# Attention steps reordered and one addition moved to VectorE; first MLP chunk: one ternary tile and the block transposes moved

## The diff under test

In attention, for every batch:
- `rest` (rows += neg_diag * w2 * v_next) was a scaling on ScalarE and an addition on GpSimd; it is one scalar_tensor_tensor on VectorE.
- c_add, the sum of the taps, stands at the end of a step instead of before row_max; c_high and c_low follow one step later.
- the second half of y is read out at the end of step 3 instead of the start of step 4, on VectorE interleaved with the rest of that step's work.

In the first MLP chunk, ternary tile (1, 0) stands ahead of the last residual, and the block transposes for the next chunk stand at tiles 7 to 10 instead of 0 to 3. The diff, without the semaphore's declaration:

```diff
--- before.py
+++ after.py
@@ -54,7 +54,7 @@
 NWQ = 4
 LAG = 2
 Q = 32
-BLOCKS_AT = 0
+BLOCKS_AT = {True: 7, False: 0}
 TR_AT = 12
 LN_AT = 2
 
@@ -598,18 +597,21 @@
                 t = slice(c * XC, (c + 1) * XC)
                 act.copy(xT_hi[:, :, t], xT_raw[:, :, t]).then_inc(xhi_done, 1)
 
+            def y_high(b, h, e, last):
+                name = ("y", h, e)
+                wait_full(act, b, name, last)
+                act.activation(yT_hi[:, e, :], main_ps[main_use(name, last)[0]], ACT.Identity,
+                               bias=u_col[:, e:e + 1]).then_inc(yhi_done, 1)
+                if last:
+                    sum_abs(name)
+
             def batch(b, last):
                 for it in range(NT):
-                    if it % (NT // 2) == 0:
+                    if it == 0:
                         for e in range(KD):
-                            name = ("y", it // (NT // 2), e)
-                            wait_full(act, b, name, last)
-                            act.activation(yT_hi[:, e, :], main_ps[main_use(name, last)[0]], ACT.Identity,
-                                           bias=u_col[:, e:e + 1]).then_inc(yhi_done, 1)
-                            if last:
-                                sum_abs(name)
-                    c_high(b, it)
+                            y_high(b, 0, e, last)
                     if it >= 1:
+                        c_high(b, it - 1)
                         probs_hi(b, it - 1)
 
                     act.wait_ge(max_ready, b * NT + it + 1)
@@ -617,15 +619,19 @@
                     act.activation(probs[:, it % 2, 0:n], score_ps[it % 2][:, a:a + n], ACT.Exp,
                                    bias=neg_max[:, it:it + 1],
                                    accum_out=row_sum[:, it:it + 1]).then_inc(probs_ready, 1)
-                    if it >= 1:
-                        scale_diag(b, it - 1)
-                    if it >= 3:
-                        normalize(b, it - 3)
                     if last:
                         sum_abs(("exp", it))
+                    if it == NT // 2 - 1:
+
+                        for e in range(KD):
+                            if e == KD - 1:
+                                normalize(b, it - 3)
+                            y_high(b, 1, e, last)
+                    elif it >= 3:
+                        normalize(b, it - 3)
+                c_high(b, NT - 1)
                 if last:
                     probs_hi(b, NT - 1)
-                    scale_diag(b, NT - 1)
                     normalize(b, NT - 3)
 
                     for d in range(KD):
@@ -651,13 +656,6 @@
 
                 act.wait_ge(c_summed, b * NT + i + 1)
                 act.copy(c_hi[:, i, :], c_sum[:, i % 2, :]).then_inc(chi_done, 1)
-
-            def scale_diag(b, i):
-
-                act.wait_ge(tap_step, b * (3 * NT) + 3 * i + 3)
-                act.wait_ge(coef_ready, b * NT + i + 1)
-                act.activation(v_next[:, i % 4, :], v_next[:, i % 4, :], ACT.Copy,
-                               scale=neg_diag[:, i:i + 1]).then_inc(diag_scaled, 1)
 
             def normalize(b, i):
 
@@ -706,14 +704,6 @@
                 pool.tensor_tensor(v_prev[:, i % 4, :], v_prev[:, i % 4, :], v_next[:, i % 4, :], ALU.add).then_inc(
                     tap_step, 1)
 
-            def rest(b, i):
-
-
-                pool.wait_ge(diag_scaled, b * NT + i + 1)
-                pool.wait_ge(rows_loaded[i % 4], (b * (NT // 4) + i // 4 + 1) * 16)
-                pool.tensor_tensor(rows[:, i % 4, :], rows[:, i % 4, :], v_next[:, i % 4, :], ALU.add).then_inc(
-                    rest_ready, 1)
-
             def inv_std(b, i):
                 pool.wait_ge(stats_ready, b * NT + i + 1)
                 pool.tensor_tensor(var_eps[:, i:i + 1], mean_var[:, i, 1:2], pool_const[:, 0:1], ALU.add).then_inc(
@@ -728,10 +718,7 @@
                         inv_std(b, it - 3)
                     if it + 1 < NT:
                         taps_of(b, it + 1)
-                    if it >= 1:
-                        rest(b, it - 1)
                 inv_std(b, NT - 3)
-                rest(b, NT - 1)
                 inv_std(b, NT - 2)
                 inv_std(b, NT - 1)
                 if not last:
@@ -812,6 +799,14 @@
                 dve.tensor_tensor(c_lo[:, i, :], c_sum[:, i % 2, :], c_hi[:, i, :], ALU.subtract).then_inc(
                     c_ready, 1)
 
+            def rest(b, i):
+
+                dve.wait_ge(rows_loaded[i % 4], (b * (NT // 4) + i // 4 + 1) * 16)
+                dve.wait_ge(tap_step, b * (3 * NT) + 3 * i + 3)
+                dve.wait_ge(coef_ready, b * NT + i + 1)
+                dve.scalar_tensor_tensor(out=rows[:, i % 4, :], in0=v_next[:, i % 4, :], scalar=neg_diag[:, i:i + 1],
+                                         in1=rows[:, i % 4, :], op0=ALU.mult, op1=ALU.add).then_inc(rest_ready, 1)
+
             def residual(b, i, last):
 
                 s, _ = main_use(("av", i), last)
@@ -839,30 +834,41 @@
                                   ALU.subtract, ALU.mult).then_inc(x1_last_ready, 1)
 
             def batch(b, last):
+                for e in range(KD):
+                    y_low(b, 0, e, last)
                 for it in range(NT):
-                    if it % (NT // 2) == 0:
-                        for e in range(KD):
-                            y_low(b, it // (NT // 2), e, last)
                     if it + LEAD < NT:
                         v_out(b, it + LEAD, ("v", it + LEAD), b, last)
-                    c_add(b, it)
                     row_max(b, it)
                     if it == NT // 2 - 1:
 
                         probs_low(b, it - 1)
                         residual(b, it - 2, last)
+                        y_low(b, 1, 0, last)
                         row_scales(b, it - 1)
-                    elif it >= 1:
-                        row_scales(b, it - 1)
-                        probs_low(b, it - 1)
-                    c_low(b, it)
-                    if it >= 3:
+                        c_low(b, it - 1)
+                        y_low(b, 1, 1, last)
+                        rest(b, it - 1)
+                        y_low(b, 1, 2, last)
                         shift_of(b, it - 3)
-                    if it >= 2 and it != NT // 2 - 1:
-                        residual(b, it - 2, last)
+                        y_low(b, 1, 3, last)
+                    else:
+                        if it >= 1:
+                            row_scales(b, it - 1)
+                            probs_low(b, it - 1)
+                            c_low(b, it - 1)
+                        if it >= 2:
+                            residual(b, it - 2, last)
+                        if it >= 1:
+                            rest(b, it - 1)
+                        if it >= 3:
+                            shift_of(b, it - 3)
+                    c_add(b, it)
                 row_scales(b, NT - 1)
                 shift_of(b, NT - 3)
                 if last:
+                    c_low(b, NT - 1)
+                    rest(b, NT - 1)
                     residual(b, NT - 2, last)
                     probs_low(b, NT - 1)
                     thresholds()
@@ -873,12 +879,14 @@
                         dve.tensor_tensor(x1T_lo[:, 0, d, :], first_ps[d], x1T_hi[:, 0, d, :],
                                           ALU.subtract).then_inc(x1T_ready[d % 2], 1)
                     ternary(dve, 0, 1)
+                    ternary(dve, 1, 0)
                     residual(b, NT - 1, last)
                     ternary(dve, 0, 2)
-                    ternary(dve, 1, 0)
                 else:
+                    c_low(b, NT - 1)
                     for c in range(2):
                         split_x(b + 1, c)
+                    rest(b, NT - 1)
                     residual(b, NT - 2, last)
                     probs_low(b, NT - 1)
                     for i in range(LEAD):
@@ -1171,8 +1179,8 @@
                         statistics(c - 1, 1 - u, f - LN_AT)
                     if not first and 0 <= f - LN_AT - 1 < CT:
                         normalize(c - 1, 1 - u, f - LN_AT - 1)
-                    if not last and 0 <= f - BLOCKS_AT < CT:
-                        transpose_blocks(c + 1, f - BLOCKS_AT, first)
+                    if not last and 0 <= f - BLOCKS_AT[first] < CT:
+                        transpose_blocks(c + 1, f - BLOCKS_AT[first], first)
                     if not last and 0 <= f - TR_AT < KD:
                         low(c + 1, 1 - u, f - TR_AT)
                 for t in range(CT):
```

More of the change, by code:

```diff
@@ L298, in attention @@
         rows_loaded = sems("rows_loaded", 4)
-        diag_scaled = sem("diag_scaled")
         rest_ready = sem("rest_ready")
```

## The program it belongs to

```python
# x: (8, 1024, 512) f32
qkv = x @ W_qkv + b_qkv
q, k, v = jnp.split(qkv, 3, axis=-1)
scores = jnp.einsum('bid,bjd->bij', q, k) * (1.0 / np.sqrt(d))
A = jax.nn.softmax(jnp.where(mask, scores, -jnp.inf), axis=-1)   # mask: causal
C = w0 * v_prev + w1 * v + w2 * v_next      # v shifted by one row down and up
out = jnp.einsum('bij,bjc->bic', A, C) - diagA[:, :, None] * (w2 * v_next)
x = _layernorm(x + out)
h = jnp.einsum('bsd,fd->bsf', x, _ternary(W1)) + b1              # 512 -> 2048
h = jax.nn.gelu(h, approximate=False)
x = _layernorm(x + jnp.einsum('bsf,df->bsd', h, _ternary(W2)) + b2)
```

## Baseline

| what | value |
|---|---|
| time, median of 3 runs | 1821.1 us (1820.49 to 1821.99) |
| profiled execution, its own time | 1825.14 us |
| its span in the profile | 1823.1 us |
| granted TensorE clock, mean | 0.983 |
| attention, roughly | 0 to 871 us |
| landing of one block move x1T_raw<-x_blocks, median | 2.3 us |
| issue of the sixteen block moves of the first chunk | 10.96 us, from 903.61 us |

### One profiled run, no edit

One profiled execution on the slowest core, in us unless ns is written; L12 is line 12 of the kernel. 1 busy time (PEld: TensorE's weight loads), 2 busy tenths in 40 slices (PEclk: granted clock), 3 DMA queues, 4 the chain that ended last, 5 costly groups with the idle time before them and its releaser, 6 DMA issues.

```text
span 1823.1 us, 23692 instructions
## 1 busy us (share of the span) xinstructions
PE 1764.3 (97%) x8018; PEld 1465.8 (80%) x8018; DVE 1093.7 (60%) x2124; ACT 517.4 (28%) x855; POOL 647.4 (36%) x647
## 2 busy tenths in 40 slices
PE   9999999999999999989799999999999999999998
PEld 6787887878788887778688888888888888888886
DVE  3576566566576566556894556555665556555554
ACT  2242423333242423346122222221222212222221
POOL 1657557464757556454201202111111202112020
PEclk9999999999999999989999999999999999999999
DMA  6324242412324242447413331233213331233201
GB/s 207 102 65 150 69 149 64 144 58 92 126 63 155 69 148 65 138 145 242 148 32 93 93 69 38 77 92 92 46 52 86 92 92 23 69 92 92 69 1 46
DMA packets 209774, 170.70 MB, mean 94 GB/s; under 512 B 138576, under 2 KB 140880, under 8 KB 209232
## 3 DMA queue, kind: packets, MB, share of 16 engines
q1 hardware_dynamic: 209744, 170.33, 32.1%
HBM read 87.44 MB, written 33.55 MB: 66 GB/s over the span
## 4 chain that ended last, share of the span: by engine, by line
PE 85%; DVE 5%; POOL 5%; issue 2%; DMA 1%; ACT 1%; SPq 0%; POOLq 0%; DVEq 0%; ACTq 0%
PE psum L464 32%; PE psum L1043 25%; PE psum L1029 25%; PE psum L500 1%; POOL v_next L703 1%; POOL c_sum L698 1%; POOL v_prev L706 1%; POOL v_prev L700 1%; PE psum L574 1%; DVE c_lo L812 1%; DVE c_sum L807 1%; POOL rows L714 1%; DVE diag_junk L776 1%; DVE rows L820 0%; DVE bn L824 0%
## 5 line engine op out<-in xcount | busy, mean ns | idle before, releaser
L1043 PE MATMUL psum<-w2t,hid_hi 128*128 128x512 f32 x1024 | 399.9, 391 | 9.2 <-DVE hid_lo L1139 9.2
L1029 PE MATMUL psum<-x1T_hi,weights 128*128 128x512 f32 x1024 | 399.1, 390 | 0.9 <-issue 0.9
L1043 PE MATMUL psum<-w2t,hid_lo 128*128 128x512 f32 x1024 | 399.9, 391 | 0.0
L1029 PE MATMUL psum<-x1T_lo,weights 128*128 128x512 f32 x1024 | 398.7, 389 | 0.0
L1078 ACT ACTIVATE hid<-psum,b_col 128x512 f32<-128x512 f32 x256 | 176.6, 690 | 734.9 <-PE psum L1029 716.7
L1137 DVE CAST hid_hi<-hid 128x512 fp32r<-128x512 f32 x256 | 123.5, 482 | 348.5 <-ACT hid L1078 346.6
L1043 PEld LDWEIGHTS psum<-w2t,hid_hi 128*128 128x128 f32 x1024 | 192.7, 188 | 50.5 <-issue 10.7
L1029 PEld LDWEIGHTS psum<-x1T_hi,weights 128*128 128x128 f32 x1024 | 192.7, 188 | 41.6 <-issue 1.3
L1043 PEld LDWEIGHTS psum<-w2t,hid_lo 128*128 128x128 f32 x1024 | 193.0, 188 | 40.2
L1029 PEld LDWEIGHTS psum<-x1T_lo,weights 128*128 128x128 f32 x1024 | 192.7, 188 | 40.0
L1139 DVE TENSOR_TENSOR hid_lo<-hid,hid_hi 128x512 fp32r<-128x512 f32 x256 | 203.5, 795 | 8.8
(11 more groups left out here) (90 smaller groups left out, 2759.7 us busy)
## 6 DMA issues: line engine op xcount, KB each, us to landing
rows<-x_in SPq DMA_DIRECT2D x64, 256.0 KB, 2.9
x_scratch<-rows SPq DMA_DIRECT2D x64, 256.0 KB, 2.1
stage<-x_scratch SPq DMA_DIRECT2D x16, 1024.0 KB, 5.5
x_rows<-x_scratch SPq DMA_DIRECT2D x15, 1024.0 KB, 6.8
x1T_raw<-x_blocks SPq DMA_DIRECT2D x240, 64.0 KB, 2.3
out<-stage SPq DMA_DIRECT2D x15, 1024.0 KB, 8.6
v_prev<-v SPq DMA_DIRECT2D x64, 224.0 KB, 2.6
v_next<-v SPq DMA_DIRECT2D x64, 224.0 KB, 2.5
```

The costliest lines, as they stand in the source:

```text
L1029: mm = pe.matmul(main_ps[f % 2], w1t[:, d, f * P:(f + 1) * P], part[:, u, d, :], start=(d == 0 and part is x1T_hi), stop=(d == KD - 1 and ...
L1043: mm = pe.matmul(out_ps[t], part[:, f % 4, t * P:(t + 1) * P], w2t[:, f, :], start=(f == 0 and part is hid_hi), stop=(f == KF - 1 and part ...
```

## On the chip

Change in run time: -0.52%.

| what | before | after |
|---|---|---|
| time, median | 1821.99 us (5 runs, 1820.49 to 1825.37) | 1812.71 us (5 runs, 1811.78 to 1814.58) |
| ratio | | 0.9948, 95% interval 0.9933 to 0.9962 |
| profiled execution, its own time | 1825.14 us | 1811.78 us |
| its span | 1823.1 us | 1810.0 us |
| granted TensorE clock, mean | 0.983 | 0.992 |

The kernel became faster by 9.3 us (0.5%), not by the 39 us of the forecast. Attention gave 17.9 us in the profiled executions, the MLP took 4.8 us back.

The account below looks back on a forecast made before the run. The prediction took TensorE, busy 97% of the span, to bound the kernel. Attention 32 us plus MLP 9 us minus 2 us for late block moves gave 39 us: 1821 - 39 = 1782 us, between 1766 and 1806.

Parts of the forecast that it names:

- What bounds the kernel: Whole kernel: TensorE, busy for 97% of the span, so a change pays only where it closes a wait of TensorE.
- GpSimd's taps hold the mid-batch chain up: Attention, step 3: VectorE stands at c_add until the taps arrive (480.70), delaying row_max, the exponential and the second y half.
- 21 to 25 us less waiting for yT_lo: Attention, mid-batch: of TensorE's 29.4 us in nine waits for yT_lo, 21 to 25 us were expected to go.
- 9 us of clock: Attention: eight mid-batch waits, each followed by 1.6 us lost to a lowered clock, make 12 us; 9 counted as gain.
- VectorE gets some 0.75 us more per tile; its 60% has room for that: Attention: `rest` moved to VectorE adds some 0.75 us per tile, which VectorE's 60% busy share was said to absorb.
- The MLP gains 7 us: First MLP chunk: transposes at tiles 7 to 10 and the moved ternary tile save 7 of 9.2 us waiting for hid_lo.
- 2 us were counted: First MLP chunk: 2 us of clock gained, beside the 7 us of waiting for hid_lo.
- The block moves: MLP: sixteen moves, 10.96 us to issue and 2.3 to land, end near tile 14; 2 us of new wait.
- The strongest way to the other side: Attention: later taps cause some 5 us waits in eight batches; MLP: moves stall ScalarE; 1826 us; slower got 0.04.
- the likeliest case: Whole kernel: 1782 us expected, 39 us saved; faster by over 0.2% got 0.93.

## Looking back

### Why the prediction missed: a cause, and three terms of the sum

The main cause of what was measured. The change made the kernel 9.3 us faster (1821.99 to 1812.71 us). Attention's new order ended the waits of about 3 us in the middle of the batches, which had each been followed by a lowered TensorE clock: the mean granted clock rose from 0.983 to 0.992 of full, worth 16.5 us of the span. About 13 us of that belong to the change; 3.4 us lie ahead of the first batch, where the clock differs between kernels with the same work. TensorE's total waiting didn't fall at all, from 50.1 to 52.1 us, because `rest` on VectorE put shorter waits in the place of the long ones and the late block transposes made a new one. With `rest` left out of the computation the changed kernel took 1782.99 us, 29.7 us less, and the waits for v and xT_lo (19.4 us) were gone. This is where most of the expected gain went; the 29.7 us are an upper bound, since the work of `rest` was gone too, and the new order with `rest` left on GpSimd wasn't measured.

- **What bounds the kernel: right.** TensorE is busy for 97% of the span before and after, and only its waits and its clock moved the time.
- **GpSimd's taps hold the mid-batch chain up: wrong.** The forecast had VectorE standing at c_add (480.70 us) until GpSimd's taps came. VectorE's timeline before shows 0.35 us of waiting there and hardly any other gap between 468.5 and 489 us. It was late by its own work, with c_add at 1.76, the diagonal at 1.40 and c_low at 1.53 us beside a busy GpSimd, where they take 0.68, 0.27 and 0.69 us alone; and the second half of y stood on ScalarE behind a normalization that waited for VectorE's shift_row, behind c_low. The kernel before with `rest` alone taken from GpSimd and given to VectorE took 1822.56 us against 1821.22 for before: nothing gained, with mid-batch waits of 2.3 us and more although in the batch looked at c_add of that step waited for nothing. The attention changes with their order, and the MLP as before, took 1809.74 us: against the kernel with `rest` alone moved it is the order that gave 12.8 us. In it, the read-out of y begins ahead of c_low and shift_row instead of behind them; which of the moves did it wasn't separated.
- **21 to 25 us less waiting for yT_lo: right in size,** 22.9 us (29.4 to 6.5), though misread in two places. Eight of the nine waits, 24.1 us, stood in the middle of the batches and all went; the ninth, at the start of the last batch, grew from 5.3 to 6.5 us. And TensorE waited there not with the scores of tile 4 but with a product of y, for the bank that the first yT_lo of the half frees. **9 us of clock: too little;** all eight mid-batch falls went, about 13 us. In the traces 3.4 us of the difference don't belong to the change: from 20 to 30 us, ahead of the first batch, the granted clock was 0.66 in the profiled execution before and 1.00 after, and it was 0.67 and 0.83 in two other kernels with the same work there.
- **"VectorE gets some 0.75 us more per tile; its 60% has room for that": this step failed.** The sum put the new work of VectorE at nothing. `rest` took 1.305 us a tile, c_add rose from 1.035 to 1.319 us beside it, and the share of the whole span says nothing of the steps where VectorE has no gap. There `rest` and c_add stand ahead of the read-out of v tile 6, whose bank TensorE needs: 1.4 us in each batch, and 1.2 us more at each batch's end. In sum 15.7 us for v and 3.7 us for xT_lo, all new, and none with `rest` left out. At the end of attention VectorE stood in the last `rest` for 5.6 us until its rows had landed, and TensorE's wait there grew from 2.0 to 8.1 us; with this one `rest` put behind probs_low the kernel took 1807.18 us, 5.5 us less.
- **The MLP gains 7 us: wrong in sign.** From its first matmul to the end it takes 4.8 us more (950.7 to 955.5). The waits for hid_lo fell by 4.4 us where 7 was counted, and the lowered clock behind them before (0.68 from 890 to 900 us) went, where 2 us were counted. The block moves were timed rightly, 12.2 us to issue and 2 to land, ending near tile 14, but their price was taken as 2 us and is 8.2 us of waiting and a clock of 0.73 in the next 10 us, another 2.7 us. In ScalarE's order the cast for the next chunk stands ahead of gelu(13): gelu(12) began at 902.73 us, the cast waited 15.9 us for the moves, and gelu(13) began only at 919.88. With the transposes back at tiles 0 to 3, nothing else changed, this wait was gone (the waits for hid_lo were 10.0 us instead of 4.8) and the MLP took 951.3 us; the time was 1810.02 us, whose interval meets that of the whole change, so the cost is shown by the traces rather than by the times.
- **The strongest way to the other side** (taps start later, a wait of 5 us elsewhere in each batch): it came in part and in another form, 2.6 us in three pieces, from VectorE. The taps did start later: GpSimd stood 205.9 us ahead of them until c_low was done, against 34.5 before. But VectorE never waited for them at c_add (0.0 us). It was priced at the full 40 us, and kept out of the likeliest case; its own sum gives 1827 us (1782 + 40 + 5), not 1826.

On the clock. In after no wait of 1.4 us was followed by a lower clock in the middle batches; before, each of the waits of 2.8 to 3.4 us there was. With VectorE delayed so that the wait was 2.7 us, the kernel took 19.2 us more, of which the waits themselves are 10.7 us, and the clock fell behind six of eight. With `rest` alone moved, seven waits of 2.3 to 2.6 us were each followed by 0.86 to 0.88 in the 12 us behind. The Trainium skill, TensorE: Matmul & The Clock Gate, "Why this matters for your kernels", has the rule that longer idle gaps between bursts of matmuls bring the clock to its lower level; the traces agree as to the direction (0.87 in 12 us behind 2.9 us of waiting, 1.00 behind 1.4 us), and the kernel with the delay shows that the same gap doesn't always do it.

On VectorE beside GpSimd. c_add and `rest` both read two SBUF tensors; they took 0.68 and 0.75 us at the shortest and up to 1.79 us beside GpSimd. The Trainium skill, GPSIMD Engine Reference, "1. Specifications", names contention for the SBUF interfaces that GpSimd shares with VectorE, for VectorE instructions with two SBUF inputs; the trace agrees, since v's read-out from PSUM kept its 0.68 us beside the same GpSimd operations.

### What to carry to other kernels

Where an engine is put down as late, look at its own timeline ahead of the wait: whether it was idle or busy there decides if work should be taken from the engine that it waits for or from itself. Work that moves to an engine of lower share must be priced where it lands in that engine's order, at the duration that it has beside its neighbours, and with whatever it waits for, since everything behind it waits too. And count a wait of TensorE with the clock behind it: here waits of 3 us gave way to three short ones a batch, and the kernel gained time though the sum of all its waits stayed the same.

### What the runs showed that was not expected

- Moving 0.78 us a tile from GpSimd to VectorE in the old order cost nothing that the times show (1822.56 against 1821.22 us). VectorE's busy time rose by 26.7 us and not by the 49.9 of `rest`, as other operations became shorter, c_add from 1.035 to 0.796 us on average.
- The clock ahead of the first batch differs between executions with the same work: 0.66, 0.67, 0.83 and 1.00 from 20 to 30 us in four kernels. That is up to 3.4 us of span, more than a third of the effect measured here.
- Waits of 2.7 us at the same place of each batch brought the clock down in six batches of eight; the times of that kernel spread over 9.3 us, those of the changed kernel over 2.8 us.
